# A turn of three layers on three tiles in place of three layers on two, with layer 2's short unit split between engines

### What does this kernel compute?

```python
x0 = xk = stack([tbl_f[ids[:, f]] for f in range(39)], axis=1)      # 1024 x 39 x 16
for idx, (W, b) in enumerate([(w0, b0), (w1, b1), (w2, b2)]):       # 128 outputs each
    z = relu(einsum('bhd,bkd,hks->bsd', x0, xk, W) + b[None, :, None])
    if idx != 2:
        xk = z[:, :64, :]               # 64 outputs go on as the next layer's factor
        direct.append(z[:, 64:, :])     # 64 are summed
    else:
        direct.append(z)
z = concatenate(direct, axis=1).sum(axis=-1)                        # 1024 x 256
h = concatenate([z, dense_ctx], axis=1)                             # 1024 x 272
h = maximum(h @ W_top1 + b_top1, 0); h = maximum(h @ W_top2 + b_top2, 0)
y = h @ W_top3
```

### What was edited?

Unit 2e becomes a split unit of three chunks with low parts by VectorE; 2a and 2c stay native with four. A turn `t` takes layer 2 of tile t, layer 1 of tile t + 2 and layer 0 of tile t + 3, in new orders; unit 2a is formed in one piece. Three places hold high and low parts for all split units. The turns before and after the whole ones (t from -3 to -1 and from 29 to 31) take only the layers whose tile exists. Ahead of the first low parts GpSimd looks up tiles 0 to 3. The last two tiles' layer 2 stands alone at the end, with the network's first matmuls between them. The diff's core (the index bookkeeping and the epilogue's buffers are left out):

```diff
-    "2a": (NATIVE, 12, 16), "2b": (POOL, 0, 4), "2c": (NATIVE, 8, 12), "2d": (POOL, 4, 8),
-    "2e": (NATIVE, 16, C1 - 1), "2s": (STACKED, C1 - 1, C1),
+    "2a": (NATIVE, 15, C1 - 1), "2b": (POOL, 0, 4), "2c": (NATIVE, 11, 15), "2d": (POOL, 4, 8),
+    "2e": (OWN, 8, 11), "2s": (STACKED, C1 - 1, C1),
...
+AHEAD = (3, 2, 0)
+FIRST = -AHEAD[0]
+WHOLE = TILES - AHEAD[0]
+FORMED = ["2b", "2c", "2d", "2e", "2a", "0a", "0b", "1b", "1e", "1d", "1c", "1a"]
+HIGHS = ["2b", "2d", "2s", "2e", "0a", "1b", "1s", "1d", "1c"]
+OWN_LOWS = ["2s", "2e", "0a", "1s", "1c"]
+POOL_LOWS = ["2b", "2d", "1b", "1d"]
+TAKEN = ["2c", "2b", "2a", "2s", "2d", "2e", "0b", "0a", "1s", "1e", "1b", "1d", "1a", "1c"]
...
+PARTS = {"0a": 0, "1c": 0, "2b": 1, "2e": 1, "1b": 1, "2d": 2, "1d": 2}
...
 # GpSimd
-            rows_free(2, 0)
-            gather(2, 0, 0, SLOTS)
-            low_parts(START, "1b")
-            low_parts(START, "1d")
-            rows_free(3, 1)
-            gather(3, 1, 0, EARLY)
+            for tile in (2, 3):
+                rows_free(tile, tile % 2)
+                gather(tile, tile % 2, 0, SLOTS)
+            low_parts(-2, "1b")
+            low_parts(-2, "1d")
+            rows_free(4, 0)
+            gather(4, 0, 0, EARLY)
+            low_parts(-1, "1b")
+            low_parts(-1, "1d")
...
                 low_parts(t, "2b")
-                gather(t + 3, 1 - half, EARLY, MIDWAY)
                 low_parts(t, "2d")
-                low_parts(t, "1b")
-                gather(t + 3, 1 - half, MIDWAY, SLOTS)
-                rows_free(t + 4, half)
-                low_parts(t, "1d")
-                gather(t + 4, half, 0, EARLY)
+                if look_up > 0:
+                    gather(t + 4, half, EARLY, SLOTS)
+                if there(t + 2):
+                    low_parts(t, "1b")
+                    low_parts(t, "1d")
+                if look_up > 1:
+                    rows_free(t + 5, 1 - half)
+                    gather(t + 5, 1 - half, 0, EARLY)
...
 # VectorE, a whole turn
+                    form2(t, half)                  # 2b, 2c, 2d, 2e, 2a
+                    layer0(t, "0a")
+                    stacked_low_parts(t, "2s")
+                    layer0(t, "0b")
+                    low_parts(t, "2e")
+                    low_parts(t, "0a")
+                    dve.wait_ge(x1_ready, 2 * (t + 3))
+                    form(t, half, "1b", x1)
+                    dve.wait_ge(x1_swapped, 4 * (t + 3))
+                    form(t, half, "1e", x1)
+                    form(t, half, "1d", x1)
+                    stacked_low_parts(t, "1s")
+                sum01(t)
+                    form(t, half, "1c", x1)
+                    sum2(t)
+                    form(t, half, "1a", x1)
+                    low_parts(t, "1c")
...
 # ScalarE, a whole turn
+                    factor1(t)
+                    direct0(t)
+                    high_parts(t, "2b")
+                    high_parts(t, "2d")
+                    factor1_swapped()
+                    high_parts(t, "2s")
+                    factor2(t)
+                    high_parts(t, "2e")
+                    high_parts(t, "0a")
+                    direct1(t)
+                    factor2_swapped(t)
+                    high_parts(t, "1b")
+                    high_parts(t, "1s")
+                    high_parts(t, "1d")
+                    outputs2(t)
+                    copy_rep(t + 4)
+                    high_parts(t, "1c")
```

More of the change, by code:

```diff
@@ L70 @@
 }
[L74 to L88, removed]
@@ new lines, with there, at, units_of @@
+TAKEN = ["2c", "2b", "2a", "2s", "2d", "2e", "0b", "0a", "1s", "1e", "1b", "1d", "1a", "1c"]
+RING = 4
+PARTS = {"0a": 0, "1c": 0, "2b": 1, "2e": 1, "1b": 1, "2d": 2, "1d": 2}
+PLACES = 3
+def there(tile):
+    return not isinstance(tile, int) or 0 <= tile < TILES
+def at(r, round_):
+    return isinstance(r, int) and r == round_
+def units_of(steps, r):
+    units = [u for u in steps if there(r + AHEAD[int(u[0])])]
+    return sorted(units, key=lambda u: u[0] != "1") if at(r, -2) else units
+def count(steps, r, unit=None, of=lambda u: True, ago=0):
+    def number(units):
+        return sum(of(u) for u in units)
+    def upto(units):
+        return number(units[:units.index(unit) + 1]) if unit else 0
+    if isinstance(r, int):
+        r -= ago
+        return sum(number(units_of(steps, q)) for q in range(FIRST, r)) + upto(units_of(steps, r))
+    return count(steps, 0, of=of) + upto(steps) - number(steps) * ago + r * number(steps)
@@ L123, with of_kind, of_place, of_parts @@
+def of_kind(kind):
+    return lambda u: UNITS[u][0] == kind
+def of_place(i):
+    return lambda u: PARTS.get(u) == i
+def of_parts(u):
+    return u in PARTS
+def slot(r, unit):
+    return (count(FORMED, r if isinstance(r, int) else 0, unit) - 1) % RING
+assert len(FORMED) % RING == 0
+assert all(sorted(steps, key=lambda u: u[0] != "2") == steps for steps in (FORMED, HIGHS, OWN_LOWS, POOL_LOWS, TAKEN))
 H1 = 512
@@ L175, in tower @@
         b2_sb = sb("b2_sb", [P, 1])
-        z = sb("z", [P, 2, BATCH])
+        z01 = sb("z01", [P, BATCH + SAMPLES])
+        z2 = sb("z2", [P, BATCH])
         wt1_sb = sb("wt1_sb", [P, 2, H1])
@@ L264, in tower @@
         pool_lo_ready = sem("pool_lo_ready")
-        used = {NATIVE: sem("native_used"), OWN: sem("own_used"), POOL: sem("pool_used"),
-                STACKED: sem("stacked_used")}
+        native_used = sem("native_used")
+        stacked_used = sem("stacked_used")
+        parts_used = [sem("parts_used_%d" % i) for i in range(PLACES)]
         x1_ready = sem("x1_ready")
@@ L300, in low_parts @@
                 _, first, end = UNITS[unit]
[L301 to L305, removed]
+                n, i = end - first, PARTS[unit]
+                pool.wait_ge(hi_ready, count(HIGHS, t, unit, of_parts))
+                nc.gpsimd.tensor_tensor(parts_lo[:, i, 0:n, :], prod[:, slot(t, unit), 0:n, :],
+                                        parts_hi[:, i, 0:n, :].bitcast(F32), ALU.subtract
                                         ).then_inc(pool_lo_ready, 1)
@@ L364, in _ @@
[L364 to L368, removed]
+            turn(TILES - 6, 0)
+            turn(TILES - 5, 1, look_up=1)
+            turn(TILES - 4, 0, look_up=0)
+            pool.wait_ge(prod_ready, count(FORMED, WHOLE - 1, "0b"))
             nc.gpsimd.memset(wt1c_parts[:, :].bitcast(F32), 0.0).then_inc(top_zeroed, 1)
             nc.gpsimd.memset(ctx_parts[:, :].bitcast(F32), 0.0).then_inc(top_zeroed, 1)
-            for unit in POOL_LOWS[1]:
-                low_parts(TILES - 2, unit)
@@ L373, in _ @@
-            for unit in POOL_LOWS[2]:
-                low_parts(END, unit)
+            for t in range(WHOLE, TILES):
+                turn(t, t % 2, look_up=0)
         @block.sync
@@ L451, in _ @@
             load_rotations(0)
-            for letter in SPREAD:
+            for letter in "qrp":
                 load_spread(0, letter, 0)
@@ L460, in _, with turn @@
                 sp.dma_start(dst, src).then_inc(top_loaded, 16)
-            reload_rotations(1, 1, START)
+            reload_rotations(-3, 1)
             sp.wait_ge(x0_written[1], 16 * WRITES)
-            for letter in SPREAD:
+            for letter in "qrp":
                 load_spread(1, letter, 1)
             write_x0(2, 0)
-            def reload(t, half, write=True, more=True):
-                reload_rotations(t + 2, half, t)
-                for letter in SPREAD:
-                    reload_spread(t, letter, half)
[L471 to L480, removed]
+            reload_rotations(-2, 0)
+            write_x0(3, 1)
+            reload_rotations(-1, 1)
+            def turn(t, half, more=True):
+                for letter in "qrp":
+                    reload_spread(t, letter, half)
+                if there(t + 4):
+                    write_x0(t + 4, half, more)
+                    reload_rotations(t, half)
+            with sp.Fori(0, WHOLE - 4, 2) as t:
+                turn(t, 0)
+                turn(t + 1, 1)
+            for t in range(WHOLE - 3, TILES - 2):
+                turn(t, t % 2, more=False)
             sp.wait_ge(prod_ready, count(FORMED, TILES - 2, "2e"))
@@ L526, in products @@
                 _, first, end = UNITS[unit]
[L527 to L533, removed]
-                for c, m in parts:
[L535 to L538, removed]
@@ L539, in products, with low_parts @@
-                last.then_inc(half_ready if half == 0 else prod_ready, 1)
-            def low_parts(t, unit, rows=P):
+                parts = ((0, end - first),) if unit[1] != "e" else ((0, UNIT // 2), (UNIT // 2, UNIT // 2))
+                for c, m in parts:
+                    last = nc.vector.tensor_tensor(prod[:, slot(t, unit), c:c + m, :], left(c, m), right(c, m), ALU.mult)
+                last.then_inc(prod_ready, 1)
+            def low_parts(t, unit):
                 _, first, end = UNITS[unit]
-                dve.wait_ge(hi_ready, count(HIGHS, t, unit, (OWN, POOL)))
```

(249 more changed lines are left out.)

261 lines of the change are left out of this document (92 added, 169 removed).

### Where does the old version spend its time?

The page is one execution under the profiler, slowest core; times in us unless marked ns, Lnnn a source line. Parts: engine busy times, 40 slices in busy tenths (PEclk is TensorE's granted clock), DMA queues, the critical chain, the costliest instruction groups (busy, mean ns, idle before and its releaser), DMA issues.

```text
span 1228.0 us, 14017 instructions
## 1 busy us (share of the span) xinstructions
PE 1195.4 (97%) x3894; PEld 731.6 (60%) x3894; DVE 1074.1 (87%) x695; ACT 781.4 (64%) x866; POOL 916.1 (75%) x457
## 2 busy tenths in 40 slices
PE   2899999999999999999999999999999999999999
PEld 1456666665666666566665666666556666665666
DVE  1789999999989999999999999999999999999973
ACT  1466666666666666666667666666766666676673
POOL 6687778778777877877787787778778778874540
PEclk9999999999999999999999999999999999999999
DMA  7997555566655456655556765555666555566000
GB/s 177 238 210 164 129 125 122 130 160 156 143 123 130 117 135 160 157 138 123 127 118 142 157 160 128 127 127 115 150 156 155 131 124 120 125 152 154 6 0 1
DMA packets 65547, 163.19 MB, mean 133 GB/s; under 512 B 20865, under 2 KB 38305, under 8 KB 53250
## 3 DMA queue, kind: packets, MB, share of 16 engines
q1 hardware_dynamic: 55298, 160.45, 54.9%
q0 software_dynamic: 10240, 2.64, 2.2%
HBM read 158.67 MB, written 4.20 MB: 133 GB/s over the span
## 4 chain that ended last, share of the span: by engine, by line
POOL 59%; issue 25%; PE 12%; DVE 1%; DMA 1%; ACT 1%; POOLq 0%; SPq 0%; DVEq 0%; ACTq 0%
POOL pool_lo L304 35%; POOL gathered L314 24%; PE ps L723 5%; PE ps L728 2%; PE ps L730 2%; PE ps L729 2%; DVE prod L537 1%; DMA x_rot<-x_rows 1%; PE ps L786 0%; ACT ps L821 0%; ACT pool_hi L824 0%; PE ps L788 0%; PE ps L787 0%; PE ps L796 0%; DMA gathered<-table,rows_sb 0%
## 5 line engine op out<-in xcount | busy, mean ns | idle before, releaser
L537 DVE TENSOR_TENSOR prod<-x_spread,ps 128x2048 f32<-128x2048 f32 (+1 forms) x416 | 723.3, 1790 | 101.0 <-ACT ps L821 72.5
L304 POOL TENSOR_TENSOR pool_lo<-prod,pool_hi 128x2048 fp32r<-128x2048 f32 x128 | 588.3, 4610 | 191.1 <-ACT pool_hi L824 190.7
L723 PE MATMUL ps<-prod,w_sb 128*128 128x512 f32 x1408 | 631.1, 593 | 0.5 <-DVE prod L537 0.5
L723 PEld LDWEIGHTS ps<-prod,w_sb 128*128 128x128 f32 x1408 | 266.5, 189 | 275.4 <-issue 252.0
L314 POOL DMA_INDIRECT gathered<-table,rows_sb x320 | 324.7, 1015 | 84.5 <-issue 79.0
L821 ACT ACTIVATE ps<-ps,b_sb 32x512 f32<-32x512 f32 (+1 forms) x384 | 248.1, 646 | 133.0 <-PE ps L713 114.8
L824 ACT ACTIVATE pool_hi<-prod 128x2048 fp32r<-128x2048 f32 x128 | 245.0, 1914 | 132.6 <-DVE prod L537 132.6
L728 PE MATMUL ps<-pool_lo,w_hi 128*128 128x512 f32 x512 | 230.3, 450 | 4.6 <-POOL pool_lo L304 0.8
L729 PE MATMUL ps<-pool_hi,w_lo 128*128 128x512 f32 x512 | 200.1, 391 | 0.0
L730 PE MATMUL ps<-pool_hi,w_hi 128*128 128x512 f32 x512 | 200.0, 391 | 0.0
L824 ACT ACTIVATE own_hi<-prod 128x1536 fp32r<-128x1536 f32 x64 | 108.7, 1698 | 83.7 <-DVE prod L537 83.7
(11 more groups left out here) (61 smaller groups left out, 457.8 us busy)
## 6 DMA issues: line engine op xcount, KB each, us to landing
x_spread<-x_rows SPq DMA_DIRECT2D x256, 256.0 KB, 5.8
x_rot<-x_rows SPq DMA_DIRECT2D x32, 768.0 KB, 8.0
x_rot<-x_rows SPq DMA_DIRECT2D x32, 576.0 KB, 5.2
x_spread<-x_rows SPq DMA_DIRECT2D x128, 128.0 KB, 2.8
x_rot<-x_rows SPq DMA_DIRECT2D x32, 256.0 KB, 8.4
x_rep<-x_rows SPq DMA_DIRECT2D x32, 192.0 KB, 2.9
x_rot<-x_rows SPq DMA_DIRECT2D x32, 192.0 KB, 5.3
gathered<-table,rows_sb POOLq DMA_INDIRECT x320
```

What stands on the lines that cost most here:

```text
L304: nc.gpsimd.tensor_tensor(pool_lo[:, i, 0:end - first, :], prod[:, slot(t, unit), 0:end - first, :], pool_hi[:, i, 0:end - first, :].bitca ...
L537: last = nc.vector.tensor_tensor(prod[0:rows, slot(t, unit), c - first:c - first + m, :], left(rows, c, m), right(rows, c, m), ALU.mult)
L723: mm = nc.tensor.matmul(out_ps, w_native[rows, c - native_first, :], prod[rows, slot(t, unit), c - first, :], start=begin, stop=finish)
```

### How long did it take before?

| what | before |
|---|---|
| median of 3 runs | 1229.76 us (1228.41 to 1230.73) |
| the profiled execution: its time, its span | 1229.84 us, 1228.0 us |
| busy in the span: TensorE, VectorE, GpSimd, ScalarE | 97%, 87%, 75%, 64% |
| busy from 300 to 658 us: TensorE, VectorE, ScalarE, GpSimd | 356.66, 327.56, 235.62, 283.07 us |
| VectorE's waits for ScalarE's factors / for GpSimd's low parts, whole span | 72.5 us / 27.5 us |
| granted TensorE clock, mean | 0.999 of full speed |

### What did the forecast say?

TensorE was taken to bound each turn. From 1229.8 us: 19 saved over 29 turns, 10 lost at the start, 3 lost at the end, 1.5 saved in three shorter turns, giving about 1222 us, range 1211 to 1233.

### Faster or slower?

Run time went up by 6.8%.

| what | after |
|---|---|
| median of 4 runs | 1313.97 us (1311.49 to 1314.8) |
| ratio to before (1229.54 us, 4 runs) | 1.0683, 95% interval 1.0665 to 1.0702: slower |
| the profiled execution's span | 1311.9 us |
| busy in the span: TensorE, VectorE, GpSimd, ScalarE | 91%, 86%, 75%, 62% |

A forecast was written before the change was run, and what follows sets the result against it.

The forecast's parts named there:

- The split takes 0.52 us a turn from TensorE: Unit 2e's three chunks on TensorE: 0.69 us each when split, against about 0.86 native, saving 0.52 us a turn.
- a turn is 0.65 us shorter: Whole turn: 35.15 us instead of 35.80, from the split's saving and part of TensorE's 0.3 us of stalls.
- the 0.98 us read as TensorE's wait: TensorE inside a turn: said to wait only briefly, once 0.98 us for GpSimd's low parts.
- VectorE has about 34.5 us of work in a turn: VectorE: 32.76 us busy plus one more 1536-wide subtraction of 1.75 us, still under TensorE's remaining 35.0.
- The deeper order makes VectorE's wait for ScalarE go: Each layer's factor made most of a turn ahead, so VectorE's wait, 2.06 us at one place, should go.
- a turn takes 35.15 us: Whole turn in the loop: expected 35.15 us, 0.65 less, about 19 us over 29 full turns.
- GpSimd's longer look-ups at the start cost about 10 us: Start: ten more look-ups of 1.25 us push first low parts from 51.65 to about 60 us; about 10 us lost.
- The last two tiles' layer 2, alone at the end, lose 3 us: End of the kernel: this layer 2 runs alone, limited by VectorE and GpSimd, losing 3 us.
- about 19 us over 29 of them: Whole turns: 0.65 us less each, about 19 us saved over 29 full turns.
- The strongest way to slower: VectorE waits over 1 us a turn for prod slots; turn stays 35.7 us, longer start makes 1238 us; slower 0.16.
- The rival explanation, that the split overloads VectorE: Experiments' theory: 2e's additional subtraction fills VectorE, 34.6 us busy a turn, and TensorE waits on that; no chance given.

### Why was the prediction wrong?

The forecast was 1222 us, faster than before; the kernel took 1313.97 us against 1229.54, 6.8% slower. The main cause of the slowdown is a ring through four engines that the new order of work closes: the last look-ups of a tile by GpSimd, their trip to HBM and back as x_rep, ScalarE's copy of x_rep, the high parts of 1c queued behind that copy, VectorE's low parts of 1c queued ahead of the products of 2b, and GpSimd's low parts of 2b, which stand ahead of the next look-ups. It takes 37.8 us, more than TensorE's work in a turn (35.3 us). Moving only VectorE's low parts of 1c to behind the next turn's 2b took the kernel from 1313.97 to 1247.1 us and the turn from 37.79 to 35.32 us.

Point by point, each step of the forecast and what came of it:

- The split takes 0.52 us a turn from TensorE, and with some of its waits gone a turn is 0.65 us shorter: held in the main. With the ring cut, TensorE never waits from 300 to 658 us, and the turn is 35.32 us against 35.80 before, 0.48 less. The 35.80 is a little low, as it counts from the first turn on: in the middle of the run before, VectorE's subtraction at 604.65 us comes again at 640.60 and 676.55, every 35.95 us, and against that the gain is the 0.6 us forecast. There was little waiting to win: the 0.98 us read as TensorE's wait is a weight load's, and by the start times the matmul behind it came only some 0.3 us late.
- VectorE has about 34.5 us of work in a turn, less than TensorE: held. It is busy 348.67 us of 358 with the ring cut, 34.4 us of a turn.
- The deeper order makes VectorE's wait for ScalarE go, and a turn takes 35.15 us: this is the step that failed. A turn took 37.79 us. The wait for the factors went (72.5 us to 8.4), but the order made another: 101.4 us in 33 waits for high parts. The forecast added up each engine's work and the distance between a factor and its use. It did not follow ScalarE's own order to see what each operation there waits for. The copy of x_rep now waits for rows that were looked up in the same turn: last look-up 626.84, rows written at 629.25, x_rep copied at 634.79. In the kernel before, the rows were written at 597.59, x_rep loaded at 604.76 and copied only at 633.57, at once when ScalarE came to it:

```profile
597.59 0.42 SPq L403 DMA_DIRECT2D x_rows<-gathered  x1
...
604.76 0.62 SPq L414 DMA_DIRECT2D x_rep<-x_rows  x1
...
633.57 0.59 ACT L824 ACTIVATE ps<-x_rep 128x512 f32<-128x512 f32 x1
```

- GpSimd's longer look-ups at the start cost about 10 us: the mechanism held, and the size of the whole start was off. The first low parts begin at 61.9 us (60 was said, 51.65 before), and with tile 3's look-ups put behind them (ScalarE's copy of x_rep moved in both kernels compared) the first whole turn began 8.9 us earlier and the kernel took 6.8 us less. But the start loses more than that. The first matmul of the loop comes at 119.8 us instead of 67.6:

```profile
67.61 3.59 PE L723 MATMUL ps<-prod,w_sb 128*128 128x512 f32 x8
```

```profile
119.82 3.59 PE L735 MATMUL ps<-prod,w_sb 128*128 128x512 f32 x8
```

  Of these 52.2 us about 26 are additional work (two more layers 0 of 5.5 us and one more layer 1 of 14.8, an estimate by 0.86 us a native and 0.69 us a split chunk), and about 26 are lost. TensorE waited there for one engine after another: 6.13 us for GpSimd's low parts of 1b until 66.46 us, 4.80 us for ScalarE until 91.70, 3.98 us for VectorE's stacked product until 103.72. In the two stretches with these waits its mean granted clock is lower too (the kernel before from 50 to 70 us, then the kernel after):

```profile
50.00:70.00 20.00, 19.22 (x63) 11.61 (x62) 17.56 (x10) 10.74 (x11) 16.99 (x7) 1.00 1.02 242
```

```profile
50.00:70.00 20.00, 8.43 (x16) 5.03 (x17) 11.01 (x7) 7.37 (x7) 17.24 (x12) 0.72 1.04 230
...
90.00:110.00 20.00, 14.31 (x33) 7.79 (x34) 16.83 (x11) 16.20 (x19) 9.07 (x2) 0.76 0.42 106
```

  TensorE is busy 8.43 of 20 us at a mean granted clock of 0.72 of full speed, and later 14.31 at 0.76, against 19.22 at 1.00. How the other 17 us of the start divide was not tried.
- The last two tiles' layer 2, alone at the end, lose 3 us: too little. In the kernel with only VectorE's low parts of 1c moved, the loop's whole turns run from 118.42 to 1141.28 us, and the kernel ends at 1244.0:

```profile
118.42 3.59 PE L736 MATMUL ps<-prod,w_sb 128*128 128x512 f32 x8
...
1141.28 3.59 PE L736 MATMUL ps<-prod,w_sb 128*128 128x512 f32 x8
```

  The end takes 102.7 us. In the kernel before it took 46.9, from 1181.1 to 1228.0, with one layer 1 and two layers 2 less, which are 44.6 us of work by the same estimate. So some 11 us are lost there. The whole turns of this kernel do gain what was forecast, about 19 us over 29 of them (35.27 us each over the whole loop, against (1181.1 - 67.6) / 31 = 35.92 in the kernel before), but some 25 us lost in its start and 11 in its end outweigh them. By these estimates that is why it is still 17.6 us, or 1.5%, slower than before, and why 1222 us would have been missed even without the ring.
- The strongest way to slower is VectorE waiting for slots of `prod` until GpSimd has subtracted: not what happened. That wait came once, 8.8 us long. It came in every turn (51.9 us in 28 waits) only when five instead of two look-ups of a tile were made in the turn before, and that kernel was still 37.5 us faster than the change.
- What the forecast also left out: VectorE's and GpSimd's subtractions run one after the other. With ScalarE's copy of x_rep moved behind 1c's high parts the ring was loosened, but 1c's subtraction took 4.16 us instead of 2.29, because it met GpSimd's, and the turn stayed at 36.45 us (1278.89 us). With that subtraction moved as well it took 2.29 us, and the turn 35.32 us (1246.7 us).

The rival explanation, that the split overloads VectorE, has no support: the same split runs at 35.32 us a turn once VectorE's low parts of 1c are moved. Multiplying 2e natively again, all else as in the change, gave 1345.42 us, but it also made VectorE wait for a slot of `prod` until TensorE had used it (160.3 us in all), so that run alone doesn't price the split.

### What carries over to other kernels?

When a loop is pipelined more deeply, follow each engine's queue once around: write down what every operation waits for, and see whether a late one (here a copy fed by DMA) stands ahead of one that another engine needs. A ring through several engines can bound a turn while every engine alone has time left. Then the operation that is last in one turn and first in the way of the next is the one to move: one operation behind another gave back 66.9 us of the 84.4 us (1313.97 - 1229.54) that the change had cost. The longer start and end of a deeper pipeline are paid for once in a run, and are worth pricing by what each engine waits for there: here they cost more than all the whole turns won.

### What did the runs show of the hardware?

A subtraction of VectorE with both operands in SBUF and one of GpSimd ran one after the other. With ScalarE's copy of x_rep moved, VectorE's was issued at 618.38 us while GpSimd worked to 620.38, and ended at 622.54 (4.16 us instead of 2.29), 2.16 us after GpSimd's. In two more runs, where it started later beside GpSimd's (with five early look-ups, and with 2e native), it ended 2.15 us after it as well. VectorE's products, which read one operand from PSUM, kept their 2.28 us beside GpSimd's subtractions (at 629.04 and 631.83 us in the kernel after, while GpSimd subtracted from 626.85 to 635.98). This agrees with the Trainium skill, "SBUF — State Buffer", section "Who interferes with whom": a VectorE instruction with two SBUF inputs contends with a GpSimd instruction that reads SBUF, and the one that comes second waits for the whole of the other.

GpSimd's look-ups waited for VectorE's subtractions too. Most took 0.94 us; the one issued at 637.40 us in the kernel after, while VectorE subtracted from 637.26 to 639.55, took 2.97 and ended 0.8 us after it:

```profile
637.40 2.97 POOL L328 DMA_INDIRECT gathered<-table,rows_sb  x1 [0.30 <-issue]
```

In the turn shown three of ten look-ups were lengthened so (2.97, 2.25 and 1.36 us), in a turn of the kernel before one (1.60 us), and the mean of a look-up over the whole run is 1234 ns after, against 1015 before. The two of 2.25 and 1.36 us lie in the ring and make up 1.7 of its 37.8 us.
